# State-space pipeline: the order in which TensorE adds decays and incoming state of eight heads

### What is the reference?

```python
def step(state, inp):          # one time step, 8 heads, head size 64, state size 64
    dA_t, dt_t, B_t, C_t, x_t = inp
    state = state * dA_t[:, :, None, None] + (dt_t[:, :, None] * x_t)[..., None] * B_t[:, None, None, :]
    y = jnp.einsum('bhpn,bn->bhp', state, C_t)
    return (state, y)
_, ys = jax.lax.scan(step, init, (tm(dA), tm(dt), tm(Bm), tm(Cm), tm(xs)))
y = jnp.moveaxis(ys, 0, 1) + Dp[None, None, :, None] * xs
y = _rmsnorm(y.reshape(Bsz, L, D_INNER) * jax.nn.silu(z), gnorm_w, 1e-05)
return x + jnp.einsum('ble,de->bld', y, W_out)
```

### What was edited?

The loop over the four pairs of heads is split in two. Before, each pair had its two decay products followed at once by its two state products. After, the eight decay products come first, and the eight state products follow. The waits ahead of the loop and the signal behind it stay where they were. The start flag is set for the first pair alone, and the stop flag for the last.

```diff
                 for m in range(NX):
                     for j in range(2):
-                        mm = pe.matmul(k_y[n % 2][j * HD:(j + 1) * HD, m * P:(m + 1) * P], xdt[n % 2][:, 2 * m + j, :], CB[r][:, 2 * m + j, :], start=True, stop=last)
-                    if with_state(n):
+                        mm = pe.matmul(k_y[n % 2][j * HD:(j + 1) * HD, m * P:(m + 1) * P], xdt[n % 2][:, 2 * m + j, :], CB[r][:, 2 * m + j, :], start=(m == 0), stop=(last and m == NX - 1))
+                if with_state(n):
+                    for m in range(NX):
                         for j in range(2):
                             half = slice(j * DS, (j + 1) * DS)
-                            mm = pe.matmul(k_y[n % 2][half, m * P:(m + 1) * P], carried[half, m, :], EB[n % NEB][half, m, :], start=False, stop=True)
+                            mm = pe.matmul(k_y[n % 2][half, m * P:(m + 1) * P], carried[half, m, :], EB[n % NEB][half, m, :], start=False, stop=(m == NX - 1))
                 mm.then_inc(S["y_done"], 1)
```

### What does the profiler show before the change?

How to read it: one execution, slowest core, us unless ns; L and a number is a source line. 1 busy time by engine, 2 the same in 40 slices (tenths; PEclk the granted TensorE clock), 3 DMA queues, 4 the chain that set the end, 5 groups by cost and what they waited for, 6 DMA issues and landing times. The chain is left out here.

```text
span 5661.3 us, 60718 instructions
## 1 busy us (share of the span) xinstructions
PE 5128.4 (91%) x20903; PEld 2356.8 (42%) x20903; DVE 3930.8 (69%) x7261; ACT 2122.4 (37%) x3395; POOL 1297.8 (23%) x1066
## 2 busy tenths in 40 slices
PE   6999999999215699999999999599999999999999
PEld 2333333333115344444444444245555554444443
DVE  3666666766689599999999999146666665044556
ACT  2333333332000366676666666133333332332111
POOL 0000000000000001111111111288888880710000
PEclk9999999999557799999999999799999999999999
DMA  4244243110200234433344433222222221217775
GB/s 188 97 160 175 101 167 145 71 45 19 43 0 4 74 91 114 120 117 109 112 113 120 117 112 99 76 55 52 51 55 61 52 52 53 60 51 228 222 223 182
DMA packets 361968, 564.49 MB, mean 100 GB/s; under 512 B 112432, under 2 KB 187156, under 8 KB 361016
## 3 DMA queue, kind: packets, MB, share of 16 engines
q1 hardware_dynamic: 249392, 290.50, 17.8%
q0 software_dynamic: 77696, 200.59, 10.8%
q10 hardware_dynamic: 34568, 69.49, 3.4%
HBM read 312.56 MB, written 247.66 MB: 99 GB/s over the span
## 5 line engine op out<-in xcount | busy, mean ns | idle before, releaser
L2184 PE MATMUL tail_k_h<-tail_X,tail_w 128*128 128x512 f32 x2048 | 915.2, 600 | 21.6 <-DMA tail_T<-t2F 14.8
L1853 POOL DMA_INDIRECT tail_G<-table,tail_src_i x512 | 815.5, 1593 | 187.0 <-issue 154.5
L2295 ACT ACTIVATE tail_H<-tail_k_h,tail_b 128x512 f32<-128x512 f32 x512 | 348.9, 687 | 891.9 <-PE tail_k_h L2184 891.5
L2195 PE MATMUL tail_k_o<-tail_H,tail_w 128*128 128x512 f32 x1472 | 646.7, 592 | 0.0
L1914 DVE TENSOR_TENSOR tail_hot<-tail_lanes,tail_digits 128x16384 bf16<-128x16384 bf16 x48 | 417.2, 8692 | 256.2 <-PE tail_k_counts L2172 240.0
L2184 PEld LDWEIGHTS tail_k_h<-tail_X,tail_w 128*128 128x128 f32 x2048 | 386.6, 192 | 497.3 <-issue 466.8
L404 PE MATMUL conv_pH<-conv_Y,conv_ffn 128*128 128x512 f32 x1024 | 501.8, 620 | 4.4 <-DVE conv_Y L322 2.2
L2195 PEld LDWEIGHTS tail_k_o<-tail_H,tail_w 128*128 128x128 f32 x1472 | 280.1, 190 | 351.6 <-issue 351.6
L552 ACT ACTIVATE conv_H<-conv_pH,conv_ffn_b 128x512 f32<-128x512 f32 x256 | 175.9, 687 | 464.8 <-PE conv_pH L404 464.8
L2286 ACT ACTIVATE tail_YS<-tail_k_o,tail_b_c 128x512 f32<-128x512 f32 x184 | 126.5, 687 | 505.3 <-PE tail_k_o L2195 505.3
L404 PEld LDWEIGHTS conv_pH<-conv_Y,conv_ffn 128*128 128x128 f32 x1024 | 180.7, 192 | 301.4 <-issue 217.7
(11 more groups left out here) (390 smaller groups left out, 8631.6 us busy)
## 6 DMA issues: line engine op xcount, KB each, us to landing
running<-conv_nothing POOLq DMA_DIRECT2D x32, 3072.0 KB, 21.5
ssm_CB<-cumT SPq DMA_DIRECT2D x128, 512.0 KB, 5.2
early<-tail_YS ACTq DMA_DIRECT2D x92, 512.0 KB
tail_YE<-early SPq DMA_DIRECT2D x23, 2048.0 KB, 16.9
ssm_EB<-ecumT SPq DMA_DIRECT2D x224, 128.0 KB, 4.1
tail_ge<-gates SPq DMA_DIRECT2D x23, 1024.0 KB, 9.1
conv_X<-x POOLq DMA_DIRECT2D x16, 1024.0 KB
t<-conv_X SPq DMA_DIRECT2D x16, 1024.0 KB, 4.0
```

The source lines that it names most:

```text
L1853: pool.indirect_dma_start(G[u][:, c, :], None, D["table"], bass.IndirectOffsetOnAxis(ap=src_i[u][:, c:c + 1], axis=0), bounds_check=M - 1, ...
L2184: mm = pe.matmul(k_h[m % 3][:, :], w1[:, x, k, f * P:(f + 1) * P], X[j % 2][:, k, :], start=(k == 0), stop=(k == CH - 1))
L2195: mm = pe.matmul(k_o[o][:, :], w2[:, x, f, o * P:(o + 1) * P], H[x % 2][:, f, :], start=(f == 0), stop=(f == FT - 1))
L2295: act.activation(H[x % 2][:, f, :], k_h[m % 3][:, :], ACT.Gelu, bias=b1[:, x, f:f + 1]).then_inc(M_["gelu_in"], 1)
```

### How long did it take before?

| what | value |
|---|---|
| median of 3 runs | 5659.98 us (5656.12 to 5667.79) |
| profiled execution | 5663.11 us, its span 5661.3 us |
| PE busy over the span | 5128.4 us (91%) |
| DVE busy | 3930.8 us (69%) |
| ACT busy | 2122.4 us (37%) |
| L1121, decay products | 2048 records, 216.9 us |
| L1125, state products | 1792 records, 198.0 us |

### What was expected?

TensorE set the pace, with VectorE nearly full and taking over as the limit after some 9 us. The sum was 5660 - 9 (steady part) - 4 (fill and drain) = 5647 us, with 8 in 10 between 5630 and 5659.

### Did it help?

Change in run time: -0.33%.

The kernel after takes 5643.23 us (median of 9 runs, 5637.99 to 5656.37), the kernel before 5659.98 us (median of 9 runs, 5656.12 to 5672.16). The ratio is 0.9967, with a 95% interval of 0.9956 to 0.9977: faster by 16.8 us, a third of a per cent. The profiled execution has a span of 5640.9 us, against 5661.3 us.

A forecast was written before the change was run, and what follows sets the result against it.

The forecast's parts named there:

- That a change of shape costs time, and grouping saves it: Steady part of the layer: time may be lost at each switch between 128-row decay and 64-row state products; grouping may remove it.
- The saving of 1.08 us a chunk, 121 us in all: TensorE's sixteen products a chunk: 2 x 0.93 = 1.86 us instead of 2.94 us, over 112 chunks.
- That VectorE takes over as the limit: Steady part: VectorE, busy 1453 of 1500 us with work that doesn't shrink, becomes the limit after some 9 us.
- 9 us in the steady stretch: Steady part: the gain from VectorE's waits on TensorE, about 9 us of its 46.5 us idle time in 1500.
- 4 us at the ends of the pipeline: Fill and drain: an estimated gain of 4 us, `y_done` coming about 1 us earlier in each of a few slots.
- The way to the other side: State products collide on 64-row tiles or open sums; 0.1 us more a chunk gives 5671 us; slower by over 0.2%: 0.05.

### Why was the prediction right?

The main cause: the grouping takes about 100 us off TensorE's work, by leaving out six of eight changes of tile shape (128 rows deep to 64 rows deep, or back) in each of 112 chunks (0.149 us each), and the time fell by only 16.8 us (5659.98 to 5643.23 us) because VectorE, busy for 1453 of 1500 us of the steady stretch before, became the limit at once. With one VectorE multiply of 0.69 us a chunk left out of both kernels, the same grouping was worth 64.2 us (5654.61 to 5590.40 us).

- **That a change of shape costs time, and grouping saves it: right.** The prediction read this from a chunk of the kernel before that has no state products and so has its eight decay products in one run. After the change sixteen products took 2.05 us instead of 2.94 us. With the old alternation kept, but with the new flags and onto other columns, they took 2.94 us again and the kernel 5664.19 us (1.0004 of before, 0.9993 to 1.0014). So it is not the flags or the columns added to. That it is the shape of the tile is read from the trace: from decay products to other products of the same 128x64 shape the next record came after 0.103 us, from decay to state products after 0.203 us.
- **The saving of 1.08 us a chunk, 121 us in all: somewhat too large.** It was 0.89 us a chunk, 100 us in all. The 0.93 us taken for a run of eight came from a run that is followed by products of the same 128x64 shape; it leaves out the change at the end of the run. A run of eight that is followed by another shape takes 1.02 us. The outcome doesn't hang on it: with all state products left out as well, which had taken 114 us of TensorE's time, the kernel was only 7.4 us faster still.
- **That VectorE takes over as the limit: right.** TensorE's waits for the carried state rose from 3.8 to 57.9 us in 1500. With VectorE's multiply by the gate left out, 89 us of VectorE's instructions, the kernel before gained 6 us and the kernel after 52.8 us. With the state products left out of the kernel after, it came only to 5635.82 us.
- **The two terms of the sum, 9 us in the steady stretch and 4 us at the ends of the pipeline: close in their sum, 13 against 17 us, and both mis-sized.** That the sum came out so close is in part luck, as the two errors have opposite signs. By the starts of the chunks, the 104 chunks in the middle saved 6 us and the first 8 and last 15 chunks 10 us. The 9 us for the middle took it that VectorE's waits on TensorE, about 9 us, would all go, but 6.3 us of such waits are still there after the change. The 4 us for the ends counted about 1 us in each of a few slots; it came to 10 us over 23 chunks, 0.4 us a chunk, against 0.06 us a chunk in the middle. VectorE wasn't full there before the change (busy for 52 of the 60 us from 1940 us on, and for 41 of the 60 us from 3500 us on), so more of TensorE's saving can come through; no run tested the ends alone. One caution on that split: in the kernel with the old alternation and other columns, the first 8 chunks took 105.2 us where before they took 101.7 us, so a term of 5 us at one end is uncertain by a few us.
- **The way to the other side, state products that collide when they come in one run: it did not happen.** The run of eight state products takes 1.02 us, as that of eight decay products does.

### What carries over to other kernels?

Before a saving on one engine is counted, look at the second-busiest engine over the same stretch: here the time fell only until that one was full, 6 us out of some 81 us in the 104 chunks of the middle. Most of the rest turned into waits of the first engine. Group small TensorE products by the shape of their tile: here each change between 128x64 and 64x64 cost 0.149 us, as much as two thirds of the two 128-column fp32 products between the changes (0.218 us). To get the rest of such a saving, cut the work of the engine that took over: the multiply worth 6 us before the regrouping was worth 53 us after it.

### What did the runs show of the hardware that was not expected?

TensorE's new idle time cost it clock. In the steady stretch from 2000 to 3500 us the kernel before shows no record of a lowered clock; the kernel after has nine short stretches, 30 us together, at the lower of the two levels (1.2 instead of 2.4 GHz). Each began within 1.7 us of the end of a wait of TensorE of 2.08 to 2.59 us; six other waits of 2.19 to 2.21 us were followed by none. One stretch follows the wait of 2.54 us that ended at 2570.68 us: the run of state products behind it took 1.92 us, where 1.09 us is usual. Windows of the kernel after, up to that point, over it and behind it (the granted clock is the third number from the end):

```profile
2560.00:2571.70 11.70, 9.16 (x69) 5.00 (x67) 10.53 (x24) 11.58 (x22) 1.01 (x2) 1.00 0.59 163
2571.70:2578.00 6.30, 6.30 (x30) 3.46 (x28) 6.19 (x14) 1.28 (x3) 1.74 (x4) 0.73 0.46 166
2578.00:2600.00 22.00, 22.00 (x100) 10.93 (x99) 21.59 (x52) 12.21 (x24) 4.43 (x4) 1.00 0.38 88
```

With the state products left out, where TensorE idles most, the granted clock of the whole steady stretch was 0.97. So an engine that waits gives back part of its slack in slower work. In the time it can show little here, as VectorE's waits on TensorE were 6.3 us in all; how much of those the clock made, no run took apart. The single records showed another thing that the prediction hadn't used. The state products of even and odd heads read different 64-row halves and write different partitions of the same bank. Their records come in pairs that start 7 ns apart in both kernels, as those of the decay products do.
